# Expert layers of a hybrid block: three pairs of PSUM banks for the first layer, and one bank shared by two transposes

**Profiler page.** How to read it: one execution, slowest core, us unless ns; L and a number is a source line. 1 busy time by engine, 2 the same in 40 slices (tenths; PEclk the granted TensorE clock), 3 DMA queues, 4 the chain that set the end, 5 groups by cost and what they waited for, 6 DMA issues and landing times. The chain is left out here.

```text
span 5350.8 us, 105339 instructions
## 1 busy us (share of the span) xinstructions
PE 3926.0 (73%) x39792; PEld 2402.4 (45%) x39792; DVE 3064.8 (57%) x7767; ACT 1624.7 (30%) x2710; POOL 1137.1 (21%) x1736
## 2 busy tenths in 40 slices
PE   7874776878676378787877777777878618899881
PEld 5864665857565133434443443535353412333220
DVE  2278679485974027575666665665757534444443
ACT  2223223232323003232323324232323204444440
POOL 2000001010100012323232414132332432333330
PEclk9876676767665689798988888898979859999995
DMA  3100000101000220000000000000000002222224
GB/s 144 49 10 2 10 10 3 18 3 18 3 11 6 81 81 5 13 5 13 5 13 5 13 5 12 2 11 7 7 11 5 13 24 77 71 71 68 68 65 130
DMA packets 223650, 156.17 MB, mean 29 GB/s; under 512 B 168688, under 2 KB 190079, under 8 KB 222248
## 3 DMA queue, kind: packets, MB, share of 16 engines
q1 hardware_dynamic: 199020, 114.14, 8.3%
q0 software_dynamic: 20736, 27.45, 1.6%
q10 hardware_dynamic: 3456, 8.39, 0.4%
HBM read 102.74 MB, written 47.70 MB: 28 GB/s over the span
## 5 line engine op out<-in xcount | busy, mean ns | idle before, releaser
L2246 DVE TENSOR_TENSOR moe_hid<-moe_act,moe_ps 114x512 f32<-114x512 f32 x432 | 296.1, 685 | 479.4 <-ACT moe_act L2161 479.4
L2103 PE MATMUL moe_ps<-moe_xT,moe_W 64*114 64x512 f32 x1728 | 465.3, 625 | 80.8 <-DVE moe_hid L2246 69.4
L1575 ACT ACTIVATE attn_probs<-attn_ps 128x1024 f32<-128x1024 f32 x320 | 299.7, 939 | 501.3 <-PE attn_ps L1306 499.1
L1306 PE MATMUL attn_ps<-attn_q2BD,attn_qk 64*128 64x512 f32 (+1 forms) x1280 | 342.9, 611 | 129.6 <-DVE attn_mx L1821 83.3
L660 POOL MEMSET orth_A<- 32x48 f32 (+1 forms) x800 | 104.2, 130 | 1475.4 <-PE orth_ps L511 1442.4
L2264 POOL DMA_INDIRECT returned<-moe_y,moe_reply x288 | 275.6, 957 | 593.6 <-DVE moe_y L2235 515.5
L1293 PE MATMUL attn_ps<-attn_BD,attn_qk 64*128 64x512 f32 (+1 forms) x1280 | 355.7, 645 | 29.5 <-DVE attn_BD L1809 18.5
L1220 POOL TENSOR_TENSOR attn_probs<-attn_probs,attn_K 128x512 f32<-128x512 f32 x128 | 170.5, 1346 | 896.6 <-ACT attn_probs L1575 896.4
L2161 ACT ACTIVATE moe_act<-moe_ps 114x512 f32<-114x512 f32 x432 | 258.0, 597 | 283.8 <-PE moe_ps L2103 282.1
L1206 POOL DMA_INDIRECT sent<-attn_parcel,attn_place_i x288 | 287.2, 997 | 133.6 <-issue 83.8
L580 PE MATMUL orth_ps<-orth_tap,orth_Wt 32*128 32x58 f32 x5120 | 240.2, 358 | 60.6 <-DVE orth_E L775 36.6
(11 more groups left out here) (290 smaller groups left out, 7767.3 us busy)
## 6 DMA issues: line engine op xcount, KB each, us to landing
moe_W<-w SPq DMA_DIRECT2D x72, 342.0 KB
moe_W<-w SPq DMA_DIRECT2D x72, 171.0 KB
moe_x<-sent SPq DMA_DIRECT2D x72, 130.0 KB
sum_got<-returned SPq DMA_DIRECT2D x16, 512.0 KB, 3.4
dft_tab<-dft SPq DMA_DIRECT2D x1, 4640.0 KB, 22.3
spectrum<-dft_spec SPq DMA_DIRECT2D x5, 928.0 KB, 3.6
orth_E<-spectrum SPq DMA_DIRECT2D x20, 232.0 KB
idft_zf<-filtered SPq DMA_DIRECT2D x1, 4640.0 KB
```

The costliest lines, as they stand in the source:

```text
L1306: last = pe.matmul(pair_banks("score", n)[:, r, late * 2 * P:4 * P], tile_of(q, 1, j)[half], q2BD[half, (TILES2 * q + t) % 2, late:2, :, : ...
L1575: act.activation(probs[:, u % RP, :, late:2].rearrange("p b i h t -> p b (i h t)"), pair_banks("score", u)[:, :, late * 2 * P:4 * P], ACT.Exp,
L2103: last = pe.matmul(ps[0:EHC, 2 * (c % 2) + w, :], W13[half, j % RING, c * EHC:(c + 1) * EHC], xT[half, j % 2, :], start=True, stop=True)
L2246: dve.tensor_tensor(hid[:, j % 2, c, :], act1[:, c % 2, :], ps[0:EHC, 2 * (c % 2) + 1, :], ALU.mult).then_inc(S["hid_done"], 1)
```

**Timings so far.**

| what | value |
|---|---|
| time, median of three runs | 5328.97 us |
| profiled execution, its own time | 5352.6 us |
| span of its trace | 5350.8 us |
| granted TensorE clock, mean of the span | 0.81 |
| busy, share of the span: TensorE, VectorE, ScalarE, GpSimd | 73%, 57%, 30%, 21% |
| first to last start of an expert matmul (L2103) | 4419.5 to 5234.0 us |

**Computes.**

```python
# flat: tokens x 64; w1, w3: 8 x 682 x 64; w2: 8 x 64 x 682
h1 = jnp.einsum('nc,ehc->neh', flat, w1)
h3 = jnp.einsum('nc,ehc->neh', flat, w3)
h = jax.nn.silu(h1) * h3
y = jnp.einsum('neh,ech->nec', h, w2)
out = jnp.einsum('ne,nec->nc', gates, y)
```

**Change tried.** The first layer gets three pairs of banks (0 to 5) instead of two, and `act1` three buffers; a chunk now waits for the product three chunks back instead of two. The second layer's result moves to bank 6. Turned tokens and turned result share bank 7, with two new waits on TensorE: tokens are turned only when the result of three slots back has been reduced, and a result is turned only when the tokens turned before it have been copied out. On ScalarE the two copies of the tokens move ahead of the fourth gate of the slot.

```diff
--- before.py
+++ after.py
@@ -2040,7 +2040,7 @@
         x = s.sb("x", [P, RING, TS, ROW])
         reply = s.sb("reply", [P, RING, TS], I32)
         xT = s.sb("xT", [P, 2, TT])
-        act1 = s.sb("act1", [EHC, 2, TT])
+        act1 = s.sb("act1", [EHC, 3, TT])
         hid = s.sb("hid", [EHC, 2, EC, TT])
         yT = s.sb("yT", [P, TT])
         y = s.sb("y", [P, RING, TS, C])
@@ -2089,18 +2089,21 @@
 
             def turn_x(i, j):
                 r = j % RING
+                n = UNROLL * i + j
                 wait_apart(pe, slot_in[r], 48 * (laps(i, j) + 1), S["apart"])
+                if not (isinstance(n, int) and n < 3):
+                    wait_apart(pe, S["y_ready"], n - 2, S["apart"])
                 for t in range(TS):
-                    last = pe.transpose(ps[0:C, 4, t * P:(t + 1) * P], x[:, r, t, 0:C], ident[:])
+                    last = pe.transpose(ps[0:C, 7, t * P:(t + 1) * P], x[:, r, t, 0:C], ident[:])
                 last.then_inc(S["x_ps"], 1)
 
             def up(i, j, c):
                 u = EC * (UNROLL * i + j) + c
-                if not (isinstance(u, int) and u < 2):
-                    wait_apart(pe, S["hid_done"], u - 1, S["apart"])
+                if not (isinstance(u, int) and u < 3):
+                    wait_apart(pe, S["hid_done"], u - 2, S["apart"])
                 for w in range(2):
                     half = slice(w * C, (w + 1) * C)
-                    last = pe.matmul(ps[0:EHC, 2 * (c % 2) + w, :], W13[half, j % RING, c * EHC:(c + 1) * EHC],
+                    last = pe.matmul(ps[0:EHC, 2 * (c % 3) + w, :], W13[half, j % RING, c * EHC:(c + 1) * EHC],
                                      xT[half, j % 2, :], start=True, stop=True)
                 last.then_inc(S["up_ps"], 1)
 
@@ -2108,7 +2111,7 @@
                 wait_apart(pe, S["hid_done"], EC * (UNROLL * i + j) + EC, S["apart"])
                 for c in range(EC):
                     half = slice((c % 2) * C, (c % 2 + 1) * C)
-                    last = pe.matmul(ps[half, 5, :], W2[:, j % RING, c, :], hid[:, j % 2, c, :], start=c < 2, stop=c >= EC - 2)
+                    last = pe.matmul(ps[half, 6, :], W2[:, j % RING, c, :], hid[:, j % 2, c, :], start=c < 2, stop=c >= EC - 2)
                 last.then_inc(S["y_ps"], 1)
 
             def turn_y(i, j):
@@ -2116,8 +2119,10 @@
                 wait_apart(pe, S["y_copied"], n + RING + 1, S["apart"])
                 if not (isinstance(n, int) and n < 1):
                     wait_apart(pe, S["y_ready"], n, S["apart"])
+                if not (isinstance(n, int) and n == SLOTS - 1):
+                    wait_apart(pe, S["x_turned"], 2 * (n + 3), S["apart"])
                 for t in range(TS):
-                    last = pe.transpose(ps[:, 6, t * P:(t + 1) * P], yT[:, t * P:(t + 1) * P], ident[:])
+                    last = pe.transpose(ps[:, 7, t * P:(t + 1) * P], yT[:, t * P:(t + 1) * P], ident[:])
                 last.then_inc(S["yt_ps"], 1)
 
             def slots(i):
@@ -2147,18 +2152,18 @@
             def x_out(i, j):
                 act.wait_ge(S["x_ps"], UNROLL * i + j + 1)
                 for w in range(2):
-                    act.activation(xT[w * C:(w + 1) * C, j % 2, :], ps[0:C, 4, :], ACT.Copy).then_inc(S["x_turned"], 1)
+                    act.activation(xT[w * C:(w + 1) * C, j % 2, :], ps[0:C, 7, :], ACT.Copy).then_inc(S["x_turned"], 1)
 
             def y_copy(i, j):
                 act.wait_ge(S["y_ps"], UNROLL * i + j + 1)
-                act.activation(yT[:], ps[:, 5, :], ACT.Copy).then_inc(S["y_copied"], 1)
+                act.activation(yT[:], ps[:, 6, :], ACT.Copy).then_inc(S["y_copied"], 1)
 
             def silu(i, j, c):
                 u = EC * (UNROLL * i + j) + c
                 act.wait_ge(S["up_ps"], u + 1)
-                if not (isinstance(u, int) and u < 2):
-                    act.wait_ge(S["hid_done"], u - 1)
-                act.activation(act1[:, c % 2, :], ps[0:EHC, 2 * (c % 2), :], ACT.Silu).then_inc(S["silu_done"], 1)
+                if not (isinstance(u, int) and u < 3):
+                    act.wait_ge(S["hid_done"], u - 2)
+                act.activation(act1[:, c % 3, :], ps[0:EHC, 2 * (c % 3), :], ACT.Silu).then_inc(S["silu_done"], 1)
 
             def slots(i):
                 for j in range(UNROLL):
@@ -2166,9 +2171,8 @@
                         silu(i, j, c)
                     if not (isinstance(i, int) and i == 0 and j == 0):
                         y_copy(i, j - 1)
-                    silu(i, j, 3)
                     x_out(i, j + 1)
-                    for c in range(4, EC):
+                    for c in range(3, EC):
                         silu(i, j, c)
 
             x_out(0, 0)
@@ -2232,7 +2236,7 @@
             def y_out(i, j):
                 dve.wait_ge(S["yt_ps"], UNROLL * i + j + 1)
                 left(i, j)
-                dve.tensor_reduce(y[:, j % RING], ps[:, 6, :].rearrange("p (t h c) -> p t c h", t=TS, h=2), AX.X,
+                dve.tensor_reduce(y[:, j % RING], ps[:, 7, :].rearrange("p (t h c) -> p t c h", t=TS, h=2), AX.X,
                                   ALU.add).then_inc(S["y_ready"], 1)
 
             def slots(i):
@@ -2243,7 +2247,7 @@
                     dve.tensor_copy(reply[:, j % RING], x[:, j % RING, :, C]).then_inc(S["step"], 1)
                     for c in range(EC):
                         dve.wait_ge(S["silu_done"], EC * n + c + 1)
-                        dve.tensor_tensor(hid[:, j % 2, c, :], act1[:, c % 2, :], ps[0:EHC, 2 * (c % 2) + 1, :],
+                        dve.tensor_tensor(hid[:, j % 2, c, :], act1[:, c % 3, :], ps[0:EHC, 2 * (c % 3) + 1, :],
                                           ALU.mult).then_inc(S["hid_done"], 1)
                         if c == 4 and not (isinstance(n, int) and n == 0):
                             y_out(i, j - 1)
```

**Effect.** Run time went down by 2.7%.

The kernel after takes 5191.56 us (median of four runs, 5179.07 to 5195.24) against 5330.43 us of the kernel before in the same session, 139 us less. The ratio is 0.9734, with a 95% interval of 0.9708 to 0.9759. The forecast was 5260 us (5249 to 5280): the direction is right and the gain is twice what was forecast.

The account below looks back on a forecast made before the run. The prediction took TensorE, 90% busy, to set the expert stage's period of 11.37 us in 72 slots. It summed 5329 - 70 (pauses removed) + 1 (added waits) = 5260 us, range 5249 to 5280.

Parts of the forecast that it names:

- the pauses ahead of chunks 0 and 2: Expert stage, TensorE: two pauses per slot, 0.59 and 0.38 us, for VectorE's product two chunks back; both go with three pairs.
- the size of the pauses: Expert stage, TensorE: idle times of 0.38 and 0.59 us, 0.97 us a slot, taken as all the waiting for products.
- the remaining 10.40 us: Expert stage: slot period without both pauses, down from 11.37 us, claimed to be TensorE's own work.
- The term of 70 us: Expert stage: gain from removing both pauses, 72 slots x 0.97 us = 70 us.
- The new waits of the shared bank: TensorE's turns of tokens and result: waits met in time, copies ending near 4709.3, result turned at 4709.85 at the earliest.
- The fear of a lower clock: TensorE without pauses granted 0.81: period 12.84 us, adding 106 us, ending at 5435 us; chance of slower 0.05.

**Why the direction was right and the size half of what was measured.**

The main cause of the gain: with two pairs of banks TensorE stood 1.92 us of each 11.37 us slot waiting for VectorE's products, and with three pairs and the earlier copies its timeline shows no wait in the slot. Its period is its own work, 9.45 us, and 72 slots x 1.92 us = 138 us is the measured 139 us (5330.43 to 5191.56 us).

**The cause was right, though two of the waits were overlooked.** A slot has six chunks, 0 to 5, of the hidden layer. The prediction said that the pauses ahead of chunks 0 and 2, for the product two chunks back, go once a chunk waits three chunks back; they went, and with them shorter waits ahead of chunks 5 and 1. With three pairs of banks, but the wait put back to two chunks, the period was 10.68 us, the same as with two pairs and only the copies moved; so the wait counts and the banks themselves don't. With two pairs, but ScalarE's and VectorE's instructions cut to a quarter of the columns, it was 9.67 us.

**The step that failed was the size of the pauses.** The prediction took a slot's pauses as the two idle times in the timeline, 0.38 + 0.59 = 0.97 us, and called the remaining 10.40 us TensorE's own work. The own work is 9.45 us and the pauses were 1.92 us. The term of 70 us should have been 138 us. There are two reasons, and both can be seen in start times:

- An idle time counts from the modelled end of the matmul before. A matmul instruction of 512 columns is shown with 0.589 us. The four of a chunk run as two pairs, and in an unbroken row the next chunk starts after 0.86 us, 0.43 us a pair, so each pair overlaps the next. When the row breaks off, the last one's tail counts as busy though the next could have started within it. So a pause shown as 0.59 us cost 1.71 - 0.95 = 0.76 us, and one shown as 0.38 us cost 0.64 us.
- The two shorter waits have no row in the timeline: 0.13 us ahead of chunk 5, and 0.33 us ahead of chunk 1, which stretched eight instructions from 1.98 to 2.31 us. The page of before counts a part of them: its 80.8 us of idle time are 1.12 us a slot, and the 38.91 us that TensorE was not busy in a stretch of 400 us, 35 slots, are nearly the same. So 0.15 us of what the prediction left out was counted as idle, and 0.80 us was counted as busy. When VectorE's and ScalarE's instructions were cut to 128 columns, with two pairs of banks, TensorE was shown busy for 400.00 of 400 us and still spent 3.96 us on chunks 5, 0, 1 and 2 where 3.75 us would do.

The Trainium skill, page "Perfetto Trace Analysis", section "Identifying the Most-Contended Engine", says that the matmul row's busy share is not a good measure of how near a kernel is to its roofline, as matmuls are pipelined. The traces agree: 90% busy before left room for 17% less time. The page "TensorE: Matmul & The Clock Gate" of the Trainium skill, section "Step-by-step: what each phase is for", gives a mechanism: one matmul's drain overlaps the next one's fill, so a row of them costs less than the sum of single ones. The traces agree that matmuls overlap, with 1.12 us for a chunk shown alone and 0.86 us from one to the next in a row; no run here tells fill and drain apart.

A better number stood in the trace before. Chunks 3 and 4 ran without a wait and took 1.91 us from their start to the start of the turn behind them, 0.96 us a chunk; chunks 5, 0, 1 and 2 took 5.45 us. 5.45 - 4 x 0.96 = 1.61 us a slot makes 116 us, and a time of about 5214 us. That is still 22 us above the measured time, as it leaves out the 0.13 us ahead of chunk 5, and as four chunks in a row take 3.68 us and not 3.84 us.

**The new waits of the shared bank were judged rightly.** The copies end 0.60 us before the result is turned. That it needs the earlier copies is shown by the kernel with three pairs and the copies left behind the fourth gate: the turn waited 1.02 us a slot, the period was 10.51 us and the time 5271.81 us.

**The fear of a lower clock did not come true.** The prediction gave a small chance to a lower clock without pauses, priced at 0.81, the mean of the whole kernel. TensorE was granted 1.00, the higher of its two levels (2.4 GHz), over 640 us without pauses, as over 770 us with them.

**What to carry to other kernels.**

Measure a pause on TensorE from the start of one matmul to the start of the next, and compare it with the same instructions in a stretch without waits; the idle column only gives a lower bound, and a busy share of 100% doesn't exclude waits. If the same group takes two lengths in one slot (1.98 and 2.31 us here), the difference is a hidden wait. A deeper rotation of banks removes waits only if what had to give up its bank is no worse off, so look at the order on the reading engine along with it: here the earlier copies alone gave 38 us, the third pair alone 59 us, and both at once 139 us.

**What the runs showed of the hardware.**

Two things were unexpected. The page's busy time of the same 1728 matmuls fell from 465.3 to 413.9 us when only the waits between them went; at a granted clock of 1.00, about 2983 matmuls of the stage were shown busy for 694.56 us with the waits and for 640.00 us without. And pauses of 1.92 us in all in each slot of 11.37 us left the granted clock at 1.00, as no pauses at all did.
